# Turn from layer 0 to layer 1 of a four-layer graph network: where the tables are made, how rows are normalised and projected

**Profile.** One profiled execution on the slowest core, in us unless ns is written; L12 is line 12 of the kernel. 1 busy time (PEld: TensorE's weight loads), 2 busy tenths in 40 slices (PEclk: granted clock), 3 DMA queues, 4 the chain that ended last, 5 costly groups with the idle time before them and its releaser, 6 DMA issues.

```text
span 5172.4 us, 89227 instructions
## 1 busy us (share of the span) xinstructions
PE 2877.6 (56%) x17877; PEld 2410.3 (47%) x17878; DVE 3001.0 (58%) x8990; ACT 1405.2 (27%) x3703; POOL 3493.7 (68%) x4307
## 2 busy tenths in 40 slices
PE   5755555451566666666677776555555555435540
PEld 1444444441266666666567776334444444324430
DVE  6755555558522222222477777756666666659995
ACT  1000000000322222222377776343333333331110
POOL 1677777771067777777788886057777777557763
PEclk7766666665788888988899999765555555568875
DMA  2122222220033333333333332022222222210001
GB/s 67 40 51 52 52 52 52 52 52 12 7 95 100 100 99 99 100 99 99 84 84 85 85 84 58 5 65 52 52 53 52 52 52 52 35 30 4 3 3 38
DMA packets 361936, 298.04 MB, mean 58 GB/s; under 512 B 82916, under 2 KB 320180, under 8 KB 361510
## 3 DMA queue, kind: packets, MB, share of 16 engines
q0 software_dynamic: 92960, 164.77, 12.7%
q1 hardware_dynamic: 264836, 131.56, 10.4%
q10 hardware_dynamic: 4098, 1.25, 0.1%
HBM read 230.88 MB, written 69.68 MB: 58 GB/s over the span
## 4 chain that ended last, share of the span: by engine, by line
POOL 35%; issue 27%; PE 16%; DVE 10%; DMA 7%; ACT 2%; POOLq 2%; DVEq 1%; ACTq 0%; SPq 0%
POOL mrow L543 11%; POOL rows L543 11%; DMA messages<-mrow,pidx 6%; POOL messages L579 5%; PE PS L897 5%; POOL edge L646 4%; PE PS L909 4%; PE PS L884 2%; POOL idxs L519 1%; PE PS L807 1%; POOL mrow L654 1%; ACT turned L1205 1%; PE PS L843 1%; PE PS L683 1%; PE PS L845 1%
## 5 line engine op out<-in xcount | busy, mean ns | idle before, releaser
L579 POOL DMA_INDIRECT messages<-mrow,pidx x830 | 816.1, 983 | 331.5 <-issue 249.0
L543 POOL DMA_INDIRECT rows<-table,idxs x840 | 801.5, 954 | 260.5 <-issue 204.1
L543 POOL DMA_INDIRECT mrow<-table,idxs x830 | 794.5, 957 | 229.3 <-issue 202.4
L830 PE MATMUL PS<-ident,onehot 128*128 128x128 f32 x830 | 231.9, 313 | 380.2 <-DVE onehot L1506 377.6
L1639 DVE TENSOR_SCALAR mrow<-pay 128x10 f32 (+1 forms) x166 | 27.3, 164 | 703.9 <-DMA messages<-mrow,pidx 703.9
L1498 DVE TENSOR_TENSOR ACC<-ACC,PS 128x129 f32 x830 | 239.7, 289 | 335.2 <-PE PS L733 233.0
L1506 DVE TENSOR_TENSOR onehot<-PS,dst_rel 128x640 f32<-128x640 f32 x474 | 387.0, 817 | 12.0
L646 POOL DMA_INDIRECT edge<-table,idxs x306 | 290.2, 948 | 86.5 <-issue 75.8
L897 PE MATMUL PS<-Hn,turned 128*128 x1680 | 233.5, 287 | 163.7 <-ACT turned L1205 163.7
L830 PEld LDWEIGHTS PS<-ident,onehot 128*128 128x128 f32 x830 | 129.7, 156 | 409.9 <-issue 204.4
L733 PE MATMUL PS<-rows,onehot 128*128 128x129 f32 x840 | 175.2, 381 | 231.9 <-DMA rows<-table,idxs 159.7
(11 more groups left out here) (471 smaller groups left out, 8588.0 us busy)
## 6 DMA issues: line engine op xcount, KB each, us to landing
edge<-in_edge_attr_dram SPq DMA_DIRECT2D x830, 64.0 KB
rows<-messages SPq DMA_DIRECT2D x280, 66.0 KB
mrow<-messages SPq DMA_DIRECT2D x280, 66.0 KB, 1.9
pay<-messages SPq DMA_DIRECT2D x280, 66.0 KB, 1.9
rows<-table,idxs POOLq DMA_INDIRECT x840
mrow<-table,idxs POOLq DMA_INDIRECT x830
messages<-mrow,pidx POOLq DMA_INDIRECT x830
edge<-table,idxs POOLq DMA_INDIRECT x306, 2.3
```

The costliest lines, as they stand in the source:

```text
L543: nc.gpsimd.indirect_dma_start(rings[h // 2][:, j % R, 0:width], None, table[:, :], bass.IndirectOffsetOnAxis(idxs[:, j:j + 1], 0)).then_i ...
L579: nc.gpsimd.indirect_dma_start(messages[:, :], bass.IndirectOffsetOnAxis(pidx[:, j:j + 1], 0), mrow[:, j, :], None, bounds_check=E - 1, oo ...
L830: nc.tensor.transpose(turn_ps(q)[:, 0:P], onehot[:, h * H + q, :], ident[:, :])
```

**Starting point.**

| what | value |
|---|---|
| median of 3 runs | 5172.55 us |
| profiled execution, its own time | 5174.19 us |
| span of the profiled execution | 5172.4 us |
| passes over node rows at the turn (VectorE, L1545 to L1557) | from 1199.75 us, 7.09 us each |
| row statistics (L1431) | 52 of 294 ns mean, twice |
| projection (L807), 13 groups | 1361.91 to 1417 us |
| second pass of layer 1 (L897) | 2530.5 to 3203.1 us, 168 units |
| idle time of TensorE ahead of L897 in that pass | 163.7 us, 168 times, ended by ScalarE's L1205 |

**Task.**

```python
h = maximum(layernorm(x), 0); x = x + L0(h, edge_index, ...)   # layer 0
h = maximum(layernorm(x), 0); x = x + L1(h, edge_index, edge_attr, ...)   # layer 1
...                                                            # layers 2 and 3 likewise

def L0(x, edge_index, W1, b1, W2, b2, gamma, beta):
    msg_sum = segment_sum(x[src], dst, N)
    local_mean = msg_sum / maximum(cnt, 1.0)[:, None]
    feature_diff = tanh(norm(x - local_mean, axis=1, keepdims=True))
    enhanced = relu(x @ W1 + b1) @ W2 + b2
    h = x + 0.2 * enhanced * feature_diff
    return (h - mean(h)) * rsqrt(var(h) + eps) * gamma + beta   # over a row

def L1(node_features, edge_index, edge_attr, W1, b1, W2, b2, U1, ub1, U2, ub2, gamma, beta):
    row, col = edge_index
    edge_features = concatenate([node_features[row], node_features[col], edge_attr], axis=-1)
    messages = softplus(edge_features @ W1 + b1) @ W2 + b2
    aggregated = segment_sum(messages, row, N)
    updated = softplus(concatenate([node_features, aggregated], axis=-1) @ U1 + ub1) @ U2 + ub2
    return (updated - mean(updated, 0)) * rsqrt(var(updated, 0) + eps) * gamma + beta
```

**Modification.** Position selection and the count of the source order move up: their VectorE steps stand beside the last sums of layer 0 and between the passes over node rows, their products on TensorE run during those passes. The remaining steps of the source tables stand after groups 1 to 7 of the projection. `be0` is added to `X` during layer 0; scaling and shifting by the row statistics is one step per block of 128 rows where it was two passes. ScalarE normalises a group and projects the one before it in turn (`norm_project`). The group that is put up for layer 1 lies in `lnp`, and the edge loads wait for layer 0's perceptron instead of for the projection. GpSimd clears `ACC`. In the second pass of layer 1 the five transposes and their copies are handed over in two parts, three and two.

```diff
@@ buffers @@
+        group1 = lnp[:, 0:4, :].rearrange("p a f -> p (a f)")
...
-            return PS[4 + q // 4][:, P * (q % 4):P * (q % 4) + P]
+            return PS[4 + q // 3][:, P * (q % 3):P * (q % 3) + P]
...
-        posF = tw[:, 0:896].rearrange("p (c e) -> p c e", e=P)
+        posF = rows[:, :, :].rearrange("p r f -> p (r f)")[:, 0:896].rearrange("p (c e) -> p c e", e=P)
...
+        pos_sel = accw[:, 0:CH * PAIRS].rearrange("p (c n) -> p c n", n=PAIRS)
+        s_tile, s_block, s_place = (accw[:, k * PAIRS:(k + 1) * PAIRS] for k in range(3))
...
@@ SyncE: loads of edges @@
-            sp.wait_ge(s_p1c, 2 * GROUPS)
+            sp.wait_ge(s_tables, 1)
+            sp.wait_ge(s_t, GROUPS)
...
@@ GpSimd @@
-            pool.wait_ge(s_tables, 2)
+            pool.wait_ge(s_tables, 3)
+            nc.gpsimd.memset(ACC[:, :, :], 0.0).then_inc(s_cleared, 1)
...
@@ TensorE @@
-            pick(posF, 6)
-            count_below(7)
+            pick(posF, 6, pos_sel)
+            count_below(6, 0)
...
                 pe.wait_ge(s_put, GROUPS * k + i + 1)
-                turn_group(group, PS[7]).then_inc(s_t, 1)
+                turn_group(group1 if k == 1 else group, PS[7]).then_inc(s_t, 1)
...
                 if not (first(i) and u == 0):
-                    pe.wait_ge(s_hot_turned, n)
-                for q in range(H):
-                    last = nc.tensor.transpose(hot_turn_ps(q), hot1[u][:, q, :], ident[:, :])
-                last.then_inc(s_hot_turn, 1)
+                    pe.wait_ge(s_hot_turned, 2 * n)
+                for part in ((0, 1, 2), (3, 4)):
+                    for q in part:
+                        last = nc.tensor.transpose(hot_turn_ps(q), hot1[u][:, q, :], ident[:, :])
+                    last.then_inc(s_hot_turn, 1)
...
-                pe.wait_ge(s_hot_turned, n + 1)
                 if not (first(i) and u == 0):
                     pe.wait_ge(s_sum1, n)
                 for q in range(H):
+                    if q in (0, 3):
+                        pe.wait_ge(s_hot_turned, 2 * n + 1 + q // 3)
                     last = nc.tensor.matmul(own_ps(q), tw[:, (h * H + q) * P:(h * H + q + 1) * P],
...
@@ ScalarE @@
-            norm_h(1, 3)
             act.wait_ge(s_fold, 1)
             nc.scalar.activation(tw[:, 0:D], PS[7][:, 0:D], ACT.Copy).then_inc(s_folded, 1)
             act.wait_ge(s_fold, 2)
             nc.scalar.activation(WA[:, 12:14, :].rearrange("p a f -> p (a f)"), PS[6][:, 0:2 * D], ACT.Copy
                                  ).then_inc(s_folded, 1)
+            norm_begin(1, 3)
 
             def project1(i):
-                act.wait_ge(s_t, GROUPS * 1 + i + 1)
-                nc.scalar.activation(hT, PS[7][:, :], ACT.Copy).then_inc(s_tc, 1)
...
-            repeat(act, GROUPS, project1)
+            norm_project(1, project1)
...
-                act.wait_ge(s_hot_turn, n + 1)
                 if not (first(i) and u < 2):
                     act.wait_ge(s_own, n - 1)
-                nc.scalar.activation(to[:, 0:512], PS[4][:, :], ACT.Copy)
-                nc.scalar.activation(to[:, 512:640], PS[5][:, 0:P], ACT.Copy).then_inc(s_hot_turned, 1)
+                act.wait_ge(s_hot_turn, 2 * n + 1)
+                nc.scalar.activation(to[:, 0:3 * P], PS[4][:, 0:3 * P], ACT.Copy).then_inc(s_hot_turned, 1)
+                act.wait_ge(s_hot_turn, 2 * n + 2)
+                nc.scalar.activation(to[:, 3 * P:5 * P], PS[5][:, 0:2 * P], ACT.Copy).then_inc(s_hot_turned, 1)
...
@@ VectorE @@
+                own = X[:, bass.ds(4 * i, 4), :]
+                done(v.tensor_tensor(own, own, over(be0, 4), ALU.add))
...
             repeat(dve, GROUPS, sum0_mlp0, done, peel=2)
...
-            repeat(dve, ITERS, lambda i: sum0(i, counts0, tpos_late), done, begin=GROUPS)
...
+            def last_blocks(*chunks):
+
+                for c in chunks:
+                    step(v.tensor_scalar(xlast[:, c:c + 1], lanes[:, c:c + 1], float(P), float(P - 1), ALU.mult, ALU.add))
+                    step(v.tensor_scalar(junk_hi, cum_hi, xlast[:, c:c + 1], None, ALU.is_le))
+                    step(v.tensor_reduce(last_b[:, c:c + 1], junk_hi, AX, ALU.add))
+
...
+            def below_pairs(*chunks):
+
+                for c in chunks:
+                    step(v.tensor_scalar(gbf[:, c, :], iota[:, :], rise[:, c:c + 1], None, ALU.is_gt))
...
+            def in_block():
+
+                step(v.tensor_scalar(tmpp, dst_rel[:, 0:PAIRS], -1.0, None, ALU.is_gt))
+                step(v.tensor_scalar(bpair, dst_rel[:, 0:PAIRS], float(P), None, ALU.is_lt))
+                step(v.tensor_tensor(tmpp, tmpp, bpair, ALU.mult))
+                step(v.tensor_scalar(bpair, tmpp, float(-NOWHERE), float(NOWHERE), ALU.mult, ALU.add))
+
+            sum0_late(GROUPS)
+            last_blocks(0, 1, 2, 3)
+            sum0_late(GROUPS + 1)
+            last_blocks(4, 5, 6)
+            step(v.tensor_tensor(rise, last_b, lanes[:, :], ALU.add))
+            sum0_late(GROUPS + 2)
+            below_pairs(0, 1, 2, 3)
+            sum0_late(GROUPS + 3)
+            below_pairs(4, 5, 6)
+            sum0_late(GROUPS + 4)
+            in_block()
+            repeat(dve, ITERS, sum0_late, done, begin=GROUPS + 5)
             sum_blocks(ITERS - 1, 1, s_seg0, s_acc0, 0)
+            v.memset(junk_hi[:, 0:1], 0.0).then_inc(s_ask0, 1)
...
+            dve.wait_ge(s_pe0, 5)
+            step(v.tensor_copy(posF[:, 0:4, :].rearrange("p c e -> p (c e)"), PS[0][:, :]))
+            step(v.tensor_copy(posF[:, 4:7, :].rearrange("p c e -> p (c e)"), PS[1][:, 0:384]))
             dve.wait_ge(s_diffa, 1)
             v.tensor_reduce(small[:, 5, :], ACC[:, :, 0:D], AX, ALU.add).then_inc(s_diff, 1)
+            dve.wait_ge(s_diff, 2)
+            for c in range(CH):
+                last = v.tensor_scalar(pos_sel[:, c, :], kpair, lanes[:, c:c + 1], None, ALU.is_equal)
+            last.then_inc(s_ask0, 1)
             dve.wait_ge(s_diffa, 2)
             step(v.tensor_tensor(BT[:, :, :], BT[:, :, :], spread(small[:, 5, :], NB), ALU.mult))
             step(v.tensor_tensor(BT[:, :, :], BT[:, :, :], Hn[:, :, :], ALU.add))
-            stats(BT, 2)
-            step(v.tensor_tensor(BT[:, :, :], BT[:, :, :], spread(small[:, 3, :], NB), ALU.mult))
-            step(v.tensor_tensor(BT[:, :, :], BT[:, :, :], spread(small[:, 4, :], NB), ALU.add))
...
-            step(v.tensor_tensor(BT[:, :, :], BT[:, :, :], over(g0, NB), ALU.mult))
-            step(v.tensor_tensor(BT[:, :, :], BT[:, :, :], over(be0, NB), ALU.add))
-            step(v.tensor_tensor(X[:, :, :], X[:, :, :], BT[:, :, :], ALU.add))
-            v.memset(small[:, 14, 0:1], 0.0).then_inc(s_wdone[0], 1)
-            v.memset(small[:, 14, 1:2], 0.0).then_inc(s_xnew[0], 1)
-
...
-            stats(X, 3)
-            norm_ready()
...
-            for c in range(CH):
-                last = v.tensor_scalar(sel[:, c, :], kpair, lanes[:, c:c + 1], None, ALU.is_equal)
-            last.then_inc(s_ask0, 1)
-            dve.wait_ge(s_pe0, 5)
-            v.tensor_copy(posF[:, 0:4, :].rearrange("p c e -> p (c e)"), PS[0][:, :])
-            v.tensor_copy(posF[:, 4:7, :].rearrange("p c e -> p (c e)"), PS[1][:, 0:384]).then_inc(s_ask0, 1)
             dve.wait_ge(s_pe0, 6)
...
-            step(v.tensor_scalar(tmpp, dst_rel[:, 0:PAIRS], -1.0, None, ALU.is_gt))
-            step(v.tensor_scalar(bpair, dst_rel[:, 0:PAIRS], float(P), None, ALU.is_lt))
-            step(v.tensor_tensor(tmpp, tmpp, bpair, ALU.mult))
-            step(v.tensor_scalar(bpair, tmpp, float(-NOWHERE), float(NOWHERE), ALU.mult, ALU.add))
...
-
-            for c in range(CH):
-                step(v.tensor_scalar(xlast[:, c:c + 1], lanes[:, c:c + 1], float(P), float(P - 1), ALU.mult, ALU.add))
-                step(v.tensor_scalar(junk_hi, cum_hi, xlast[:, c:c + 1], None, ALU.is_le))
-                step(v.tensor_reduce(last_b[:, c:c + 1], junk_hi, AX, ALU.add))
-            step(v.tensor_tensor(rise, last_b, lanes[:, :], ALU.add))
-            pairs(7, 64)
...
-            v.tensor_copy(first_block[:, 0:2 * ITERS], bpair.rearrange("p (n q) -> p n q", q=H)[:, :, 0])
-
-            step(v.tensor_scalar(tmpp, kpair, float(TILES - 1), None, ALU.is_equal))
-            step(v.tensor_scalar(junk_hi[:, 0:1], lane[:, 0:1], float(P - REST), -30000.0, ALU.is_lt, ALU.mult))
-            step(v.tensor_scalar(tmpp, tmpp, junk_hi[:, 0:1], None, ALU.mult))
-            step(v.scalar_tensor_tensor(s_shift[:, 0:PAIRS], bpair, float(P), tmpp, ALU.mult, ALU.add))
-
-            step(v.memset(group[:, 0:1], 0.0))
...
+            stats(BT, 2)
+
+            def even_out(g):
+                for q in range(4):
+                    b = bass.ds(4 * g + q, 1)
+                    of = BT[:, b, :].rearrange("p a f -> p (a f)")
+                    last = v.tensor_scalar(of, of, small[:, 3, b], small[:, 4, b], ALU.mult, ALU.add)
+                done(last)
+            repeat(dve, GROUPS, even_out, done)
+            done.wait()
```

(83 more changed lines are left out.)

**Outcome.** Faster: a run takes 1.4% less time than it did.

The kernel with the change takes 5099.93 us (median of 4 runs, 5098.55 to 5102.34), the kernel before in the same comparison 5170.44 us (5168.15 to 5172.71). The ratio is 0.9864, with a 95% interval of 0.9847 to 0.9881: 70.5 us faster. The forecast was 130 us.

The account below looks back on a forecast made before the run. The prediction took the kernel as a row of stages with their own limits: VectorE's tables at the turn, TensorE's wait for copies in layer 1's summing. Gains of 55 and 75 us sum to 130, giving 5043 us, range 5010 to 5092.

Parts of the forecast that it names:

- tables leave the path between normalising and the first group: Turn: VectorE's position and source tables alone hold the path, 48.6 us; moved elsewhere, one group's normalising remains, about 47 us gained.
- passes over node rows: Turn: one 7.1 us pass goes, two become 52 short steps of about equal sum, positions cost some 5; 1 us gained.
- projection: Turn: 4.2 us a group, 55 us over 13; normalising fits beside it; 3 us lost to TensorE starting cold.
- edges loaded early, clearing moved: Turn, between edge loads and first messages: edges resident and clearing moved to GpSimd, about 10 us gained.
- turn together: Stretch from VectorE's tables to the first messages leaving: 47 - 3 + 1 + 10 = 55 us gained.
- second pass of layer 1: Layer 1's summing, 168 units of 4.0 us: 0.45 us gained a unit, 75 us; the unit can't fall much below 3.5.
- The first half of the step: Layer 1's summing: TensorE waits 0.94 us for both copies; with three transposes first, products start about 0.5 us sooner.
- The second half: Layer 1's summing: GpSimd needs 3.44 us a unit with 0.55 idle, so the unit can't fall much below 3.5 us.
- The forecast's way to a slower kernel: Semaphores and denser VectorE slow GpSimd's one-hots: unit 4.4 us, 67 us lost, about 5184 us; chance of slower 0.03.

**Why the prediction was right in direction and wrong in size.**

The main cause of the missing gain: handing the transposes over in two parts (the split) shortened TensorE's wait in layer 1's second pass, and with that the limit moved to SyncE's queue, which issues the loads of messages. A unit (five pairs, 168 of them) went from 4.0 to 3.85 us and not to 3.55, because SyncE needs on average as much for one register load and five issues. With one of the five loads of a unit left out (its tile keeps what lay in the buffer) the pass fell from 646 to 587 us and the kernel by a further 53 us; with five loads of half the bytes the pass took 653 us; and the same omission in the unsplit kernel changed nothing (ratio 1.000, 0.9991 to 1.001).

The forecast was 130 us, 70.5 were measured. Step by step (times from the traces; what was forecast, what was found):

| step | forecast | measured |
|---|---|---|
| tables leave the path between normalising and the first group | 47 us gained | 46.7 gained (48.6 us before, 1.9 after) |
| passes over node rows | 1 us gained | 0.7 lost |
| projection | 3 us lost | 7.3 lost |
| edges loaded early, clearing moved | 10 us gained | 9.1 gained |
| turn together | 55 us gained | 47.8 gained |
| second pass of layer 1 | 75 us gained | 26.3 gained |

The projection counts here from the first group put up to the end of the last product taken over: 1317.16 to 1383.10 us after the change, and before it from 1359.56 to the end of this row, 1418.21:

```profile
1417.93 0.28 DVE L1619 TENSOR_TENSOR CT<-PS,WA 128x128 f32<-128x128 f32 x1
```

- The tables: right. The path through the table steps was read from the first table step (1311.00 us) to the first group put up (1359.56 us), and all but one group's normalising of it went.
- The passes: a pass of 7.09 us left, but the 52 short steps took 16.8 us (1268.44 to 1285.28) where the two passes that they replace took 14.2, and the position steps put back some 5 us as forecast. The assumption "about equal" was 2.6 us off. The forecast's own terms, 7.1 less 5, give 2 us and not the 1 that it added.
- The projection: mis-sized. Normalising and the tables' steps did fit between the groups. The 3 us that the forecast took off for a TensorE that starts cold didn't appear: the projection began at a granted clock of 0.50, the lower of the two levels (1.2 GHz), in the kernel before too (1359.5 to 1364 us; after, 1317 to 1322), and with the clearing by GpSimd left out it took 58.7 us, as before. The whole 7.3 us are the clearing's, which the forecast counted as a gain alone: it began at 1352.06 us, and VectorE's step of the next group, 0.43 us elsewhere, ran from 1352.29 to the clearing's end. Without the clearing the step took 0.43 us, and the time from the first group to the first message fell from 78.1 to 70.9 us. Of these 7 us the held step made 5 (the next group came 9.15 us later, not 4.21); the other 2 fall in the group behind it (6.30 us, not 4.21), where the granted clock, after a stretch of 6 us with TensorE busy for 1.7, stood at 0.50 (1358 to 1361 us) and 0.59 (1361 to 1365). The Trainium skill, page "SBUF — State Buffer", section "Who interferes with whom", names `tensor_scalar` among the VectorE operations that can take the port pair that VectorE shares with GpSimd, and has the pair held for a whole instruction by whichever issues first. The trace agrees, as far as the holding goes: a `TENSOR_SCALAR` of 5.78 us that began behind GpSimd's clearing of 5.73; no run shows the port itself.
- The second pass: here the sum failed. The first half of the step was right: the wait of TensorE fell from 0.94 to 0.45 us. The second half took GpSimd (3.44 us of work a unit) as the next limit and concluded a unit of 3.55 us; GpSimd is that limit, 3.49 us, but only once SyncE is relieved. The forecast looked at the busy times of the engines, and issuing counts as busy time of none, so it put SyncE's queue at nothing. The trace of the kernel before had it: SyncE waited for only 20 us in 540 us of the pass (135 units), so it needed some 3.85 us of each unit's 4.00. Such a number bounds the gain at once: (4.00 - 3.85) x 168 = 25 us, where 26.3 were measured. The Trainium skill, page "Perfetto Trace Analysis", section "What "DMA-bound" means", lists the issuing engine's sequencer as a limit of its own beside the DMA engines. This case agrees, with the DMA engines busy 36% of the time; but the page's sign, a track solid with DMA instructions, isn't met: five issues of 0.33 us fill 1.7 of a unit's 3.85 us, and the rest is the register load and the steps between.
- Put back together, 47.8 us from the turn and 26.3 from the second pass are 74.1; the sums of layer 0 ended 3.6 us later than before, and the stretches behind were 5.1 us shorter, which makes the 75.7 us of the two profiled spans. From these profiles the 3.6 us can't be laid to the change: in another profile of the same layer-0 code as before, the passes began at 1202.52 us, and in five of the changed code at 1201.13 to 1208.97. Whether VectorE's added steps slow GpSimd's gathers there stays open; no run isolated it.
- The forecast's way to a slower kernel, GpSimd's one-hots slowed by a denser VectorE to a unit of 4.4 us, didn't occur: in the second pass they took 0.71 us each on the mean where they took 0.70.

**What to carry to other kernels.**

Before a wait inside a loop is priced as a gain, ask every engine and every issuing queue how much of the loop's period it uses, and take the longest of these as the shortest period to expect; a queue's use is the period less its waits, since issuing is counted as nobody's busy time. A bulk instruction that is moved to an idle GpSimd can cost VectorE its length, as the clearing of 5.73 us did with a step of 0.43; such an instruction belongs where VectorE has nothing on the path. Relieving a queue pays only once it is the limit: leaving out a fifth of the loads was worth nothing before the split and 53 us after it.

**What the runs showed of the hardware.**

- The load of five values into SyncE's registers took 0.52 or 1.07 us (517/1068/1091 ns least, median, most, of 168), in both kernels and with the same instruction; what decides between the two was not found. It makes a unit of the queue 3.35 or 4.06 us.

```profile
L430 SPq TENSOR_LOAD <-regs x168: 517/1068/1091, 2475.1 to 3118.1; - x168
```

- Halving the bytes of a load didn't shorten the pass (653.0 and 646.3 us), and an issue took 0.33 us with 132 columns and with 68, so with 128 rows a load the price of issuing went by the number of loads and not by their bytes.
- A clearing of 6,760 columns by GpSimd (5.73 us) held a VectorE step (`TENSOR_SCALAR`, 512 columns from SBUF to SBUF) of 0.43 us for its whole length: 5.78 us. With the clearing left out the step took 0.43 us.
